# Key projections of the first two quads interleaved by token block under the value tiles, the second quad's weights cast by ScalarE

### Which function is being tuned?

```python
# layer 0, per batch item: N = 2048 tokens, 16 heads of 64
xn = (x - mu) / jnp.sqrt(var + LN_EPS) * gamma
q = xn @ Wq;  k, v = jnp.split(xn @ Wkv, 2, axis=-1)
q = apply_rotary(q, cos, sin) * DHEAD ** (-0.5)
k = apply_rotary(k, cos, sin)
kt = jnp.einsum('bhnd,hde->bhne', k, W_bilinear)
attn = softmax(jnp.einsum('bhid,bhjd->bhij', q, kt))
x = layernorm(x + (attn @ v) @ Wo)
# second half: xr, xk are mixes of x with the token before it
out = sigmoid(xr @ W_r.T) * (jnp.square(relu(xk @ W_k.T)) @ W_v.T)
x = layernorm(x + out)
```

### What was edited?

The order of the first ten items becomes: keys of quads 0 and 1 alternating for blocks 0, 1, 2, then key 0 block 3, query 0, key 1 block 3, query 1. Items 0 to 5 stand between the value tiles. The value job of a tile comes five tiles after its normalisation (LAG 5, before 4), and x is loaded five tiles ahead. The second quad's key weights and the bilinear weights are loaded as float32 by the SyncE queue and cast by ScalarE, the former into columns of VT that are free until the second value half; the first value weights are issued without waiting for the first x tile, and the first transpose no longer waits for the bilinear weights. The query weights of quads 0 and 1 are issued behind item 5, those of 2 and 3 and the second value weights behind item 9. The diff, cut to its core (left out: the waits on KEYS_DONE in place of 8 per quad in `squared`):

```diff
-LAG = 4
+LAG = 5
...
-ITEMS = []
-for _qd in range(NQD):
+ITEMS = [("k", _qd, _nt) for _nt in range(NNT - 1) for _qd in range(2)]
+ITEMS += [("k", 0, NNT - 1), ("q", 0, 0), ("k", 1, NNT - 1), ("q", 1, 0)]
+for _qd in range(2, NQD):
     ITEMS += [("k", _qd, nt) for nt in range(NNT)] + [("q", _qd, 0)]
...
 KEY_INDEX = {it: k for k, it in enumerate(i for i in range(NI) if ITEMS[i][0] == "k")}
+KEYS_DONE = {qd: 2 * KEY_INDEX[ITEMS.index(("k", qd, NNT - 1))] + 2 for qd in range(NQD)}
...
     start, first, rest = [], [], []
-    between = {3: [("e", 0)], 4: [("o", 0)], 6: [("b", 0)],
-               7: [("e", 1)], 8: [("o", 1)], 10: [("b", 1)],
-               11: [("e", 2)], 12: [("o", 2)], 14: [("b", 2)]}
+    between = {3: [("e", 0)], 4: [("o", 0)], 5: [("e", 1)], 6: [("o", 1), ("b", 0)],
+               7: [("e", 2)], 8: [("o", 2), ("b", 1)], 9: [("e", 3)], 10: [("o", 3), ("b", 2)],
+               11: [("e", 4)], 12: [("o", 4), ("b", 3)], 13: [("e", 5)],
+               14: [("o", 5), ("b", 4)]}
     for n in range(NTC + LAG):
...
-    def quad(g, begun=0):
-        jobs = []
-        for i in range(begun, 5):
-            it = 5 * g + i
-            jobs += [("e", it), ("o", it)]
-            if i > begun:
-                jobs.append(("b", it - 1))
-        return jobs
...
-    start += quad(0, 3) + weave(quad(1), guard(0))
-    for g in range(2, NQD):
-        extra = guard(g - 1)
-        extra[10] = [("ch", g - 2)]
-        start += weave(quad(g), extra)
+    beside = {8: [("sq", "k", 0)], 9: [("n", "k", 0), ("sq", "k", 1)],
+              10: [("n", "k", 1), ("sq", "q0", 0)], 11: [("n", "q0", 0), ("nd", 0)],
+              12: [("sq", "k", 2)], 13: [("n", "k", 2), ("sq", "k", 3)],
+              14: [("n", "k", 3), ("sq", "q0", 1), ("ch", 0)], 15: [("n", "q0", 1), ("nd", 1)],
+              16: [("sq", "k", 4)], 17: [("n", "k", 4), ("sq", "k", 5)],
+              18: [("n", "k", 5), ("sq", "q0", 2), ("ch", 1)], 19: [("n", "q0", 2), ("nd", 2)]}
+    for it in range(6, NIS):
+        start += [("e", it), ("o", it)]
+        if ITEMS[it - 1][0] == "k":
+            start.append(("b", it - 1))
+        start += beside.get(it, [])
     extra = guard(NQD - 1)
...
     WKF = A("WKF", [128, 2048], F32, offset=57344)
+    WBF = [A(f"WBF{x}", [128, 512], F32, offset=53248 + 2048 * x) for x in range(2)]
     WVB = A("WVB", [128, 4096], BF16, offset=81920)
...
+    def second_keys():
+        return VT[:].rearrange("p (t c) -> p t c", c=1024)[:, 0:4, 512:1024]
+    def key_weights(qd, cc, x):
+        lo = 256 * cc + 128 * x
+        if qd == 1:
+            return second_keys()[:, cc // 2, 256 * (cc % 2) + 128 * x:
+                                 256 * (cc % 2) + 128 * x + 128]
+        return WK[qd % 2][:, lo:lo + 128]
     def rotary(it):
-        if it == 1:
+        if it in (1, 3):
             return TROTE
...
         s_wkf = sem("wk_in_f32")
-        c_w = sem("wk_cast")
+        c_w, c_wb = sem("wk_cast"), sem("wb_cast")
         s_xt = [sem(f"xturned{i}") for i in range(4)]
...
                         ).then_inc(s_gam, 16)
-            load_x(1)
-            load_x(2)
-            load_x(3)
-            y.wait_ge(s_wbb, 32)
+            for n in range(1, 5):
+                load_x(n)
             y.wait_ge(s_wv[0], 16)
...
                 turn(n)
-                if n + 4 < NTC:
-                    if n + 4 == 14:
-                        y.wait_ge(c_w, 1)
-                    load_x(n + 4)
-                if n == 1:
+                if n + 5 < NTC:
+                    if n + 5 == 13:
+                        y.wait_ge(c_wb, 2)
+                    elif n + 5 == 14:
+                        y.wait_ge(c_w, 2)
+                    load_x(n + 5)
+                if n == 0:
                     y.dma_start(out=WKF[:], in_=wk_h[0]).then_inc(s_wkf, 16)
...
                     load_table(0)
-                elif n == 6:
-                    load_table(1)
-                elif n == 10:
-                    load_table(2)
-                elif n == 13:
-                    load_table(3)
+                elif n == 3:
+                    for x in range(2):
+                        y.dma_start(out=WBF[x][:], in_=wb_h[x]).then_inc(s_wbb, 16)
+                elif n == 4:
+                    y.wait_ge(c_w, 1)
+                    y.dma_start(out=WKF[:], in_=wk_h[1]).then_inc(s_wkf, 16)
+                elif n in (6, 9, 12):
+                    load_table(n // 3 - 1)
             for dst, src in ((MURC, mur_h), (MUKC, muk_h)):
...
                     deviation(n)
-                    if n == NTC - 1:
-                        for i in range(4):
-                            g.wait_ge(s_xt[i], 64)
-                        g.dma_start(out=WQ[0][:], in_=wq_h[0]).then_inc(s_wq[0], 16)
-                        load_wk(1)
-                        g.wait_ge(c_po, 4)
-                        for qd in range(1, NQD):
-                            g.dma_start(out=WQ[qd][:], in_=wq_h[qd]).then_inc(s_wq[qd], 16)
-                        g.dma_start(out=QT[:].rearrange("p (c n) -> p c n", c=NCH)[:, :, 1536:],
-                                    in_=wv_h[1].rearrange("p (c n) -> p c n", c=NCH)
-                                    ).then_inc(s_wv[1], 16)
                 elif kind == "o":
...
                     what, qd, nt = ITEMS[it]
+                    if it == 5:
+                        for i in range(4):
+                            g.wait_ge(s_xt[i], 64)
+                        for i in range(2):
+                            g.dma_start(out=WQ[i][:], in_=wq_h[i]).then_inc(s_wq[i], 16)
+                    elif it == 9:
+                        g.wait_ge(c_po, 8)
+                        for i in range(2, NQD):
+                            g.dma_start(out=WQ[i][:], in_=wq_h[i]).then_inc(s_wq[i], 16)
+                        g.dma_start(out=QT[:].rearrange("p (c n) -> p c n", c=NCH)[:, :, 1536:],
+                                    in_=wv_h[1].rearrange("p (c n) -> p c n", c=NCH)
+                                    ).then_inc(s_wv[1], 16)
                     if what == "k" and nt == NNT - 1 and qd + 2 < NQD:
...
-            g.wait_ge(s_x[0], 16)
             g.dma_start(out=WVB[:], in_=wv_h[0]).then_inc(s_wv[0], 16)
-            for x in range(2):
-                g.dma_start(out=WBB[x][:], in_=wb_h[x]).then_inc(s_wbb, 16)
             g.memset(NHALF[:], -0.5).then_inc(s_pool, 1)
...
                         s.copy(out=WK[0][:], in_=WKF[:]).then_inc(c_w, 1)
+                    elif n == 7:
+                        s.wait_ge(s_wbb, 32)
+                        for x in range(2):
+                            s.copy(out=WBB[x][:], in_=WBF[x][:]).then_inc(c_wb, 1)
+                    elif n == 8:
+                        s.wait_ge(s_wkf, 32)
+                        s.copy(out=second_keys(), in_=WKF[:].rearrange("p (t c) -> p t c", t=4)
+                               ).then_inc(c_w, 1)
                 elif kind == "v" and job[2] == 0:
...
                         s.wait_ge(c_b, KEY_INDEX[it] + 1)
-                        if qd >= 2:
+                        if qd == 1:
+                            s.wait_ge(a_ap, 6)
+                        elif qd >= 2:
                             s.wait_ge(v_mm, 16)
...
                     nt = ITEMS[it][2]
-                    if it < NNT:
+                    if it < NIS:
                         v.wait_ge(s_tab[nt], 16)
...
                     prev = it - 2 if it <= NIS else it - 1
-                    if it == 3:
-                        v.wait_ge(a_ap, NTC)
+                    if it == 5:
+                        v.wait_ge(a_ap, 12)
                     for k, tab in ((0, 0), (3, 3)):
...
                     x = 0 if kind == "e" else 1
-                    if what == "k" and qd == 0:
+                    if what == "k" and qd < 2:
                         for n in range(4):
...
                     if what == "k":
-                        if qd == 0:
-                            t.wait_ge(c_w, 1)
+                        if qd < 2:
+                            t.wait_ge(c_w, qd + 1)
                         else:
-                            t.wait_ge(s_wk[qd % 2], 16 * ((qd + 1) // 2))
-                        wt = WK[qd % 2]
+                            t.wait_ge(s_wk[qd % 2], 16)
                     else:
                         t.wait_ge(s_wq[qd], 16)
-                        wt = WQ[qd]
                     for cc in range(NCH):
                         lo = 256 * cc + 128 * x
-                        ins = t.matmul(out, wt[:, lo:lo + 128], cs(XBF, cc, nt),
+                        wt = (key_weights(qd, cc, x) if what == "k"
+                              else WQ[qd][:, lo:lo + 128])
+                        ins = t.matmul(out, wt, cs(XBF, cc, nt),
                                        start=(cc == 0), stop=(cc == NCH - 1))
...
                     qd = ITEMS[it][1]
-                    t.wait_ge(s_wbb, 32)
+                    t.wait_ge(c_wb, 2)
```

(4 more changed lines are left out.)

### What did one profiled run look like?

How to read it: one execution, slowest core, us unless ns; L and a number is a source line. 1 busy time by engine, 2 the same in 40 slices (tenths; PEclk the granted TensorE clock), 3 DMA queues, 4 the chain that set the end, 5 groups by cost and what they waited for, 6 DMA issues and landing times.

```text
span 954.5 us, 21745 instructions; the slowest of 8 cores (946.9 to 954.5 us)
## 1 busy us (share of the span) xinstructions
PE 808.5 (85%) x7168; PEld 332.8 (35%) x7168; DVE 546.4 (57%) x982; ACT 640.2 (67%) x680; POOL 307.4 (32%) x374
## 2 busy tenths in 40 slices
PE   0676989899999978878999798899988799996794
PEld 0232333333333323333343333344333334432441
DVE  4473566444665624786355477745547764467743
ACT  1333344577776798897888789788888978871212
POOL 2134365300346422448311223420223342132422
PEclk9798999999999999999999999999999999999697
DMA  7998910000031444610524752052475518638002
GB/s 176 275 208 203 155 34 16 15 1 3 18 81 26 85 108 78 121 28 8 86 35 79 167 122 46 2 90 38 90 162 113 89 19 161 101 84 153 18 2 88
DMA packets 41810, 80.68 MB, mean 85 GB/s; under 512 B 22120, under 2 KB 27624, under 8 KB 36840
## 3 DMA queue, kind: packets, MB, share of 16 engines
q0 software_dynamic: 7088, 39.59, 25.9%
q1 hardware_dynamic: 34616, 39.70, 14.6%
HBM read 102.07 MB, written 8.39 MB: 116 GB/s over the span
## 4 chain that ended last, share of the span: by engine, by line
PE 53%; DVE 15%; issue 12%; ACT 6%; DMA 5%; POOL 5%; SPq 1%; DVEq 0%; POOLq 0%; ACTq 0%
PE psO L1302 9%; PE psA L1280 6%; ACT PB L798 5%; PE psG L1238 5%; PE psF L1250 4%; PE psB L1280 4%; PE psL L1312 4%; DVE RSP L1047 3%; DVE XR L1024 2%; DMA XBF<-XNB 2%; PE psF L1151 2%; PE psG L1227 2%; PE psG L1175 2%; PE psF L1227 2%; PE psG L1132 2%
## 5 line engine op out<-in xcount | busy, mean ns | idle before, releaser
L798 ACT ACTIVATE PB<-psA,CVEC 128x1024 bf16<-128x1024 f32 x256 | 287.8, 1124 | 119.7 <-PE psA L1280 117.9
L798 ACT ACTIVATE PB<-psB,CVEC 128x1024 bf16<-128x1024 f32 x256 | 286.7, 1120 | 0.0
L1302 PE MATMUL psO<-PB,VT 128*32 128x512 bf16 x2048 | 139.8, 387 | 4.9 <-DVE OST L1034 4.1
L1280 PE MATMUL psB<-QT,KTT 64*128 64x512 bf16 x512 | 100.1, 384 | 32.2 <-ACT PB L798 31.8
L1280 PE MATMUL psA<-QT,KTT 64*128 64x512 bf16 x512 | 101.1, 391 | 10.7 <-ACT PB L798 8.6
L623 POOL TENSOR_TENSOR EO<-TROT,TROT 128x512 bf16<-128x512 f32 x62 | 78.5, 1288 | 83.5 <-DVE TROT L902 73.1
L703 POOL TENSOR_TENSOR QT<-OST,RSP 128x512 bf16<-128x512 f32 x31 | 40.7, 1313 | 150.6 <-DVE RSP L1047 148.7
L1047 DVE COPY RSP<-RCP 32x256 f32<-32x256 f32 x256 | 83.5, 326 | 8.2
L1312 PE MATMUL psL<-PB,ONES 128*32 128x256 bf16 x2048 | 82.0, 275 | 0.0
L584 POOL TENSOR_SCALAR RS<-MV 128x1 f32<-128x1 f32 x48 | 16.7, 349 | 184.3 <-DVE MV L835 183.8
L1302 PEld LDWEIGHTS psO<-PB,VT 128*32 128x32 bf16 x2048 | 44.0, 96 | 66.7 <-issue 44.0
(11 more groups left out here) (255 smaller groups left out, 1189.0 us busy)
## 6 DMA issues: line engine op xcount, KB each, us to landing
XTL<-xres SPq DMA_DIRECT2D x16, 512.0 KB, 6.3
XRES<-xres SPq DMA_DIRECT2D x32, 256.0 KB, 4.1
out<-Y SPq DMA_DIRECT2D x16, 512.0 KB, 2.6
WF<-wr POOLq DMA_DIRECT2D x7, 1024.0 KB, 11.3
WF<-wvf POOLq DMA_DIRECT2D x7, 1024.0 KB, 10.5
WF<-wkf POOLq DMA_DIRECT2D x6, 1024.0 KB, 12.0
WF<-wo POOLq DMA_DIRECT2D x6, 1024.0 KB, 13.2
TAB<-tab SPq DMA_DIRECT2D x4, 1024.0 KB, 8.7
```

What stands on the lines that cost most here:

```text
L798: s.activation(out=PB[u % (2 * NPV)][:], in_=SBANK[u % 2][:], func=AF.Exp, scale=f32(0.125), bias=CVEC[:, blk:blk + 1]).then_inc(f_exp, 1)
L1280: ins = t.matmul(SBANK[u % 2][:, 512 * hh:512 * hh + 512], KTT[64 * hh:64 * hh + 64, 2048 * pr + 128 * kc:2048 * pr + 128 * kc + 128], QT[ ...
L1302: t.matmul(PSO[32 * q:32 * q + 32, :], VT[:, lo:lo + 32], PB[u % (2 * NPV)][:, 512 * (q // 2):512 * (q // 2) + 512], start=(kc == 0), stop ...
```

### What were the times without the change?

| what | value |
|---|---|
| median of three runs | 960.23 us |
| profiled execution: its time, its span | 956.01 us, 954.5 us |
| spans of the eight cores | 946.9 to 954.5 us |
| busy: PE / ACT / DVE / POOL | 808.5 / 640.2 / 546.4 / 307.4 us |
| mean granted TensorE clock, share of full | 0.962 to 0.970 |
| PE busy in 24 to 48, 72 to 96, 140 to 160 us | 16.48 of 24, 14.92 of 24, 19.46 of 20 us |
| first attention matmul | 177.71 us |

### What did the forecast say?

It took the start stage as bound by data movement up to 87 us, with PE nearly full behind; -13.3 us for moved items plus 3 us of query-weight wait gave -10, from about 958.5 to 948.5 us, range 940 to 959.

### Faster or slower?

The kernel now needs 0.81% less time.

The changed kernel took 950.64 us (median of 6 runs) against 958.95 us before; the ratio is 0.9919, 95% interval 0.9900 to 0.9938, so a gain of about 8 us (0.8%). Some executions of a program fall into a slower state at a lower granted clock; they stand in the medians and are left out of all ratios here, so a ratio differs a little from the quotient of its medians. The forecast was 948.5 us with a range of 940 to 959.

A forecast was written before the change was run, and what follows sets the result against it.

The forecast's parts named there:

- Three items leave the dense stretch: 13.3 us.: Start stage: moving three more items ahead of the value tiles' end removes 3 x 4.45 = 13.3 us; PE idle covers them.
- The early start and the extra 1 MB cancel.: Start stage: issuing value weights at once saves up to 5 us; 1 MB more float32 key weights costs an estimated 5.
- The wait of 5.5 us for a rope sum may shrink.: Behind the last value tiles: the 5.51 us wait of "b" for the just-arrived block's rope sum may shrink; no gain counted.
- PE waits about 3 us for the query weights.: Quad 0's query weights, still issued after the last transpose, have less work before their use: PE waits about 3 us.
- What the stage gains reaches the end nearly whole.: Attention starts when the start stage's items end and nothing behind changes, so the stage's gain reaches the end nearly whole.

### Why was the prediction right in its total and wrong in its parts?

The main cause of the gain: the value weights and x tiles are loaded sooner, and the first transpose doesn't wait for the bilinear weights. These load edits alone, in the old kernel, started attention 5.0 us sooner, of 8.7 us for the whole change (first attention matmul at 167.0 in place of 175.8 us, mean of eight cores; the rest takes 775.7 against 776.3 us). The other 3.6 us are the three items between the value tiles: with these put back behind, all else as changed, attention began 3.6 us later. What remains of the change (order of items, casts, later value jobs, later weight loads) came out at 0.1 us, counted in this order of steps. Which of the load edits counts most wasn't tested. The forecast was a gain of about 10 us, all of it in the start stage: 13.3 us for three items moved among the value tiles, less 3 us of waiting for query weights, and nothing for the loads. Of these terms:

- *"Three items leave the dense stretch: 13.3 us."* This step failed. Net of the wait for query weights it forecast 10 us. The stretch, from the last value tile to attention, became 2.4 us shorter, and the three items were worth 3.6 us net. Two things went wrong. First, PE had no room for them where they went: in the changed kernel one core's PE was 29.74 of 30 us busy from 60 to 90 us, and without the items the last value tile began 4.3 us sooner. The prediction read PE's idle time over the whole stretch of value tiles, while near its end, in the changed kernel, the transposes were no longer what it waited for. Second, the new order put two query items two places apart, and both use the same of two pairs of tiles for their rope sums. The next sums of that parity waited until eight row moves were issued and landed, and PE behind them, 4.6 and 3.6 us on the mean core. The prediction didn't follow the tile's reuse through the new order. With tiles of their own for those sums attention began 11.2 us sooner (ratio 0.9775 in place of 0.9919), and there the three items were worth 5.0 us; the same tiles in the old kernel gave 2.8 us. The reuse thus cost some 8 us more in the changed kernel. That isn't the order alone: with three weight loads issued later, in the same order, attention began 4.5 us sooner. No run changes the order alone.
- *"The early start and the extra 1 MB cancel."* This step failed too, to the other side. The load edits alone (value weights at once, no wait for the bilinear weights, x five tiles ahead) in the old kernel made both the last value tile and attention 5.0 us sooner (ratio 0.9945). The additional float32 key weights were not in that run; with them and all else, but the three items behind, the last value tile came sooner still. The pipe of transfers wasn't full: the DMA row of the kernel before, in slices of 4.5 us, has a 9 in only 11 of its first 19 slices, not in nearly every one, and from 20 to 60 us one core went from 239 to 282 GB/s with the load edits alone, and to 293 in the changed kernel, extra megabyte and all (mean of eight cores with the load edits alone: 247 to 269).
- *"The wait of 5.5 us for a rope sum may shrink."* It was named and left out of the sum, and put down to the block that had only just arrived. GpSimd had stood in a wait for the last transpose and then issued six loads, with the sum behind them in its order. Where only two loads are issued, behind the sum, and the three items stay behind the value tiles, the wait was 0.7 us in place of 4.8 with the load edits alone (mean of eight cores), and the last value tile came 5.7 us sooner. That run also differs in the order, the casts and the lag of the value jobs, and none of the 5.7 us reached attention: the stretch behind became 5.5 us longer, with 10.5 us of waits for rope sums in place of 6.1.
- *"PE waits about 3 us for the query weights."* Right in size: 3.3 us on the mean core. They were issued at 89.67 us on one core, right behind a rope sum in GpSimd's order and well behind the last transpose, and on another they landed in 6.34 us, not 15.1.
- *"What the stage gains reaches the end nearly whole."* Right to within 3 us: attention to end took 775.7 to 778.6 us on the mean core in all kernels run. The times themselves don't separate gains of 3.6 and 5.0 us in the stage (ratios 0.9919 and 0.9919, 0.9775 and 0.9792).

That the total came out near the forecast is luck: 10 us net for items that were worth 3.6, and nothing for loads that gave 5.0.

On the clock: on one core of the changed kernel, eight key matmuls took 3.52 us right behind a wait of 4.26 us, and 1.90 us when that wait was taken away, the two levels of 1.2 and 2.4 GHz; the mean granted clock of that core from 110 to 130 us was 0.91, and 1.00 without the wait. Behind the next wait of the same core, 3.36 us, they took 1.90 us, so not every wait was followed by slow matmuls. The Trainium skill, page "TensorE: Matmul & The Clock Gate", section "What's actually happening", says that the throttled state is the default and activity releases it; by that rule, a wait can cost more than its length, and the traces agree, with 11.2 us won where 8.6 us of waits went.

The row moves of 32 KB landed 1.84 to 1.88 us after issue where the DMA engines were 0.2 busy, and 4.94 and 6.63 us beside weight loads from another engine's queue, at 0.7 and 1.05; with those loads issued later attention began 4.5 us sooner. The Trainium skill, page "DMA: Bandwidth & Descriptors", section "Issuing engines are not separate DMA queues", says that DMAs of all issuing engines run on the same 16 DMA engines and interleave; the trace agrees.

### What carries over to other kernels?

When an order of work is changed, follow each double-buffered tile through the new order. An item that keeps its tile until eight small moves have landed delays the next user; when two such items that stood five places apart come to stand two apart, on the same tile, the second is held up by the first and holds up the next (11.2 us here, against 2.8 in the old kernel). Look also at what else the DMA engines carry at that moment (4.5 of the 11.2 us). A blocking wait that an engine does for one job delays all later jobs in its list; look for it before crediting a removed transfer or matmul. And work moved under a bound stage is free only while that stage stays bound by the other resource: read PE's idle time slice by slice at the end of the stage, not as its mean.

### What did the runs show of the hardware that I had not expected?

The DMA engines of one core, shown 0.92 busy and 239 GB/s from 20 to 60 us in the kernel before, moved 282 GB/s at a share of 1.12 in the same stretch when transfers were only issued sooner and one tile further ahead. Part of that is a slack start (0.79 busy and 176 GB/s from 20 to 30 us in the kernel before, 1.08 and 268 with the earlier loads), but from 40 to 50 us too 0.89 and 229 GB/s became 1.11 and 332. A busy share of 0.9 was no sign that the transfers had reached their limit.
